# A splat and wavelet kernel: the front of tile 0 and the order of the convolution stage laid out anew

## What was changed

It replaces three tables for each axis (exponents and two bilinear weights) by one of exponents and a small one of ratios, with the other factor multiplied into the opacity. GpSimd makes products 1 to 3 and VectorE the others; VectorE makes the low halves of products 11, 15 and 17. The normalisation's scale is one power of a variance scaled beforehand. The order of turns and pixel halves in tile 0 is laid out anew. In the convolution stage the moments of images 2 and 3 move behind the first last tap of image 1, GpSimd normalises the whole right half of image 2, a subband transfer goes from ScalarE's queue back to SyncE's, the last GELU group of image 1 moves ahead of the last high half of image 2, and the bias of the very last group is written to its bank ahead of the matmuls, so that its GELU is one instruction. The diff, cut:

```diff
 
 
+NEVER = -1e34
+
+
 def profile_tables(blocks, width, start, pixel):
 
     first = (PATCH - K) // 2
-    arg = np.zeros((P, blocks, width + 1), np.float32)
-    w0 = np.zeros((P, blocks, width), np.float32)
-    w1 = np.zeros((P, blocks, width), np.float32)
+    arg = np.full((P, blocks, width + 1), NEVER, np.float32)
+    part = np.zeros((P, blocks), np.float64)
     for p in range(P):
         for k in range(blocks):
+            part[p, k] = shift(pixel(p, k)) - np.floor(shift(pixel(p, k)))
             for h in range(width + 1):
-                y = start[k] + h + shift(pixel(p, k))
-                n = int(np.floor(y)) - first
+                n = int(np.floor(start[k] + h + shift(pixel(p, k)))) - first
                 if 0 <= n < K:
                     arg[p, k, h] = -0.5 * (-5.0 + 10.0 * n / (K - 1)) ** 2
-                if h < width:
-                    w0[p, k, h] = (1 - (y - np.floor(y))) * (0 <= n < K)
-                    w1[p, k, h] = (y - np.floor(y)) * (0 <= n + 1 < K)
-    return [t.reshape(P, -1) for t in (arg, w0, w1)]
+    return arg.reshape(P, -1), part
...
                 inverse[np.arange(C), s, dc, dr, np.arange(C)] = 0.5 * sign
+    argy, party = profile_tables(NA, NRW, [r[0] for r in ROWS], lambda p, a: RB * a + p // CB)
+    argx, partx = profile_tables(NJ, NCW, [c[0] for c in COLS], lambda p, j: CB * j + p % CB)
+    both = ((1 - partx)[:, :, None] * (1 - party)[:, None, :]).reshape(P, CH)
     parts = [np.eye(P, dtype=np.float32)]
-    parts += profile_tables(NA, NRW, [r[0] for r in ROWS], lambda p, a: RB * a + p // CB)
-    parts += profile_tables(NJ, NCW, [c[0] for c in COLS], lambda p, j: CB * j + p % CB)
-    parts += [(-2.0 / PIX * (k == 0)).astype(np.float32)[:, None], np.full((P, 1), -0.5, np.float32)]
+    parts += [(-2.0 / PIX * (k == 0))[:, None], np.full((P, 1), -0.5), np.full((P, 1), GN_EPS / XS ** 2)]
+    parts += [argy, argx, party / (1 - party), partx / (1 - partx), both]
     parts += [inverse.reshape(P, P), edge_table()]
-    return np.ascontiguousarray(np.concatenate(parts, axis=1))
-
-
-CONST_W = P + NA * (3 * NRW + 1) + NJ * (3 * NCW + 1) + 2
+    return np.ascontiguousarray(np.concatenate([t.astype(np.float32) for t in parts], axis=1))
+
+
+TABLES = P + 3
+CONST_W = TABLES + NA * (NRW + 1) + NJ * (NCW + 1) + NA + NJ + CH
+LATER = GR * PATCH + 2 * P + 1 + EDGE_W
+POOL_PRODUCTS = 4
 
...
         x_sb = sb("x_sb", [P, PAIRS, H // 2 * W])
-        cst = sb("cst", [P, CONST_W])
...
 
-        FIRST_TURNS = {1: 3, 4: 4}
-        NEXT_TURNS = [{5: 0, 6: 1, 7: 2, 10: 3, 11: 4}, {12: 0, 13: 1, 14: 2, 16: 3, 17: 4},
+        FIRST_TURNS = {0: 3, 6: 4}
+        NEXT_TURNS = [{6: 0, 8: 1, 9: 2, 12: 3, 13: 4}, {12: 0, 13: 1, 14: 2, 16: 3, 17: 4},
                       {3: 0, 4: 1, 5: 2, 7: 3, 8: 4}, {}]
         TURN_WEIGHTS, FUSE_WEIGHTS = (3, 1), (3, 6)
         EXCHANGE, MOMENTS, MOMENTS_IN = (1, 6), (2, 9), (0, 3)
 
-        HI_AFTER = {0: [(0, 0)], 1: [(0, 1)], 2: [(0, 2)], 4: [(0, 3)], 6: [(0, 4)],
-                    11: [(1, 0)], 12: [(1, 1)], 13: [(1, 2)], 15: [(1, 3)], 16: [(1, 4)]}
-        LO_AFTER = {2: [(0, 0)], 3: [(0, 1)], 4: [(0, 2)], 6: [(0, 3)], 8: [(0, 4)],
-                    12: [(1, 0)], 13: [(1, 1)], 14: [(1, 2)], 16: [(1, 3)], 17: [(1, 4)]}
-        RIGHT_AFTER = 6
+        HI_AFTER = {4: [(0, 2)], 5: [(0, 3)], 9: [(0, 4), (1, 0)], 13: [(1, 1)], 14: [(1, 2)],
+                    16: [(1, 3)], 17: [(1, 4)]}
+        LO_AFTER = {4: [(0, 0), (0, 1)], 7: [(0, 2), (0, 3)], 12: [(0, 4), (1, 0)], 15: [(1, 1)]}
+        RIGHT_AFTER = 7
         POOL_RESULTS = 2
-        ACT_MOVES = (3, 2)
+        VECTOR_LO = (11, 15, 17)
         LOWER_TURN = NJ * HALF // RB // 4
...
                         sp.wait_ge((tpad_left, tpad_right)[t % 2], b - 1)
-                    for n in range(1 if (t, b) == ACT_MOVES else 2):
+                    for n in range(2):
                         subbands_move(sp, b, t, n)
...
             def normalise(q):
-                rstd, scale, bias = (gn1[:, 8 * q + n:8 * q + n + 1] for n in range(3))
-                mean, var, negm = (gn1[:, 8 * q + n:8 * q + n + 1] for n in (3, 4, 7))
+                scale, bias = (gn1[:, 8 * q + n:8 * q + n + 1] for n in (1, 2))
+                mean, var = (gn1[:, 8 * q + n:8 * q + n + 1] for n in (3, 4))
                 pool.wait_ge(var1, q + 1)
-                link(pool.tensor_tensor(rstd, var, mhalf, ALU.pow))
-                pool.tensor_scalar(scale, rstd, XS, None, ALU.mult)
-                pool.tensor_scalar(bias, mean, rstd, -XS, ALU.mult, ALU.mult).then_inc(scale1, 1)
+                pool.tensor_tensor(scale, var, mhalf, ALU.pow).then_inc(scale1, 1)
                 pool.wait_ge(scale1, q + 1)
+                pool.tensor_scalar(bias, mean, scale, -1.0, ALU.mult, ALU.mult).then_inc(bias1, 1)
                 if q:
                     pool.wait_ge(tr_done, TB)
+                else:
+                    kernel_lo(2)
+                pool.wait_ge(bias1, q + 1)
                 out_, in_ = norm_tile(q, 0, *((0, HALF) if q else (2 * NORM, 3 * NORM)))
                 pool.tensor_scalar(out_, in_, scale, bias, ALU.mult, ALU.add).then_inc(xh_pool, 1)
+
+            def mean_columns(q):
+
+                mean, negm = (gn1[:, 8 * q + n:8 * q + n + 1] for n in (3, 7))
                 pool.tensor_scalar(negm, mean, -1.0, None, ALU.mult)
                 pool.tensor_scalar(mom[:, MOM * q + MOM - 1:MOM * (q + 1)], mean, 0.5, None,
                                    ALU.mult).then_inc(negm_done, 1)
+
+            def kernel(n):
+
+                a, j = n // NJ, n % NJ
+                nr, nc_ = ROWS[a][1] - ROWS[a][0], COLS[j][1] - COLS[j][0]
+                dst = slot(n).rearrange("p (r c) -> p r c", c=nc_)
+                pool.tensor_tensor(dst, pool_rows[:, n, 0:nr].unsqueeze(2).to_broadcast([P, nr, nc_]),
+                                   gx[:, j, a, 0:nc_].unsqueeze(1).to_broadcast([P, nr, nc_]),
+                                   ALU.mult).then_inc(prod_pool, 1)
 
...
                     pool.wait_ge(tpad_right, B)
-                    pool.wait_ge(tpad_upper, 1)
                 else:
                     pool.wait_ge(res_done, b)
+                if b == 0:
+                    pool.memset(zero, 0.0)
                 link(columns_back(pool, b))
-                link(pool.tensor_scalar(k2, k2, mhalf, None, ALU.mult))
+                link(pool.tensor_scalar(k2, k2, mhalf, zero, ALU.mult, ALU.add))
                 pool.wait_ge(x1_in[b], 64)
...
             pool.tensor_tensor(ex, by_col(argx, NCW + 1), each(iv[:, :, 1, :], NCW + 1), ALU.mult).then_inc(argx_done, 1)
-            pool.wait_ge(ex_done, 1)
-            link(pool.tensor_tensor(tx, ex[:, :, :, 0:NCW], by_col(wx0, NCW), ALU.mult))
-            link(pool.tensor_tensor(gx, ex[:, :, :, 1:NCW + 1], by_col(wx1, NCW), ALU.mult))
-            link(pool.tensor_tensor(gx, gx, tx, ALU.add))
-            pool.wait_ge(opn_done, 1)
-            pool.tensor_tensor(gx, gx, each(ov, NCW), ALU.mult).then_inc(gx_done, 1)
+            for b in range(PB):
+                own, other = (ident[:, 64 * b + 32 * n:64 * b + 32 * (n + 1)].unsqueeze(2).to_broadcast([P, 32, 4])
+                              for n in range(2))
+                pool.tensor_tensor(spread[:, P * b:P * (b + 1)].rearrange("p (c k) -> p c k", k=4), own, other,
+                                   ALU.add).then_inc(spread_done, 1)
+            pool.wait_ge(prod_rows, 1)
+            pool.wait_ge(gx_done, 1)
+            kernel(1)
+            kernel(2)
+            kernel_lo(0)
+            kernel(3)
+            kernel_lo(1)
...
                 act.activation(first_negm, first_sum, ACT.Copy, scale=-1.0 / ACT_STATS).then_inc(first_step, 1)
+                kernel_hi(0)
+                kernel_hi(1)
                 act.wait_ge(first_step, 2)
                 act.activation(waste0, xs, ACT.Square, bias=first_negm,
                                accum_out=first_stats[:, 2:3]).then_inc(first_sq, 1)
 
-            first_pixels()
-
             def kernel_hi(n):
-                act.wait_ge(prod_done, n + 1)
+                if 0 < n < POOL_PRODUCTS:
+                    act.wait_ge(prod_pool, n)
+                else:
+                    act.wait_ge(prod_done, n - POOL_PRODUCTS + 2 if n else 1)
                 act.activation(kt[:, 0, KOFF[n]:KOFF[n + 1]], slot(n), ACT.Copy).then_inc(kt_hi_done, 1)
 
...
                     act.wait_ge(tr_done, TILES * TB)
-                if b == 2:
-                    act.wait_ge(dw_done, PARTS)
-                out_, in_, scale, bias = norm_subbands(b, 1, 0, HALF if b == 2 else PATCH)
-                act.activation(out_, in_, ACT.Identity, scale=scale,
-                               bias=bias).then_inc(tpad_upper if b == 2 else tpad_right, 1)
+                out_, in_, scale, bias = norm_subbands(b, 1)
+                act.activation(out_, in_, ACT.Identity, scale=scale, bias=bias).then_inc(tpad_right, 1)
 
             def tap0(b):
 
```

(179 more changed lines are left out.)

23 lines of the change are left out of this document (9 added, 14 removed).

## The program it belongs to

```python
# x: (4, 32, 96, 96) float32; _gn: per channel (x - mean) / sqrt(var + 1e-5)
x = x + _L0_conv_ref(_gn(x), sigma_x, sigma_y, opacity)
x = x + _L1_conv_ref(_gn(x), dw_w, dw_b, pw_w, pw_b, cv_w, cv_b)

# L0: each 48x48 patch is a sum of 2304 Gaussians, one for each pixel
    ax = jnp.linspace(-5.0, 5.0, K)                       # K = 21
    z = -0.5 * (xx2 / sx2 + yy2 / sy2)
    kernel = jnp.exp(z) / (2.0 * jnp.pi * jnp.sqrt(sx2 * sy2))
    kernel = kernel / kernel.max(axis=(1, 2), keepdims=True)
    kt = _grid_sample_translate(kp, tx, ty)               # bilinear, zeros outside
    weighted = colors * opacity[None, :, :]
    out = jnp.einsum('bpc,phw->bchw', weighted, kt)       # p = 2304 pixels
    out = jnp.clip(out, 0.0, 1.0)

# L1: Haar, depthwise 3x3, 1x1, 3x3, GELU, inverse Haar; 128 channels of 48x48
    ll, ch, cv, cd = _haar_dwt(x)
    t = _conv2d(t, dw_w, dw_b, groups=C4, pad=1)
    t = _conv2d(t, pw_w, pw_b, groups=1, pad=0)
    t = _conv2d(t, cv_w, cv_b, groups=1, pad=1)
    t = jax.nn.gelu(t, approximate=False)
    return _haar_idwt(ll2, ch2, cv2, cd2)
```

## The kernel as it stood

| what | before |
|---|---|
| median of 3 runs | 235.65 us |
| profiled execution: its time, its span | 235.25 us, 233.5 us |
| busy over the span: PE, DVE, ACT, POOL | 199.6, 187.7, 121.0, 123.5 us |
| moved by all transfers, slices of 5.84 us from 5.8 to 23.4 us | 229, 245, 215 GB/s |
| POOL low halves of products (L545), 10 and 8 | 14.8 and 13.5 us |
| 20 to 50.2 us: PE, DVE, ACT, POOL busy of 30.2 | 25.3, 27.3, 22.3, 29.3 us |
| 50.2 to 114 us: PE, DVE busy of 63.8 | 63.8, 52.6 us |
| 114 to 144 us: PE, DVE busy of 30.0 | 26.7, 29.3 us |
| 144 to 179.8 us: PE, DVE busy of 35.8; granted clock | 33.3, 31.8 us; 0.95 |
| VectorE's moments of images 2 and 3 (L1171 to L1176) | 136.46 to 139.77 us |

### Profiler output for the unedited kernel

The page is one execution under the profiler, slowest core; times in us unless marked ns, Lnnn a source line. Parts: engine busy times, 40 slices in busy tenths (PEclk is TensorE's granted clock), DMA queues, the critical chain, the costliest instruction groups (busy, mean ns, idle before and its releaser), DMA issues.

```text
span 233.5 us, 3447 instructions
## 1 busy us (share of the span) xinstructions
PE 199.6 (85%) x1329; PEld 127.2 (54%) x1329; DVE 187.7 (80%) x233; ACT 121.0 (52%) x231; POOL 123.5 (53%) x82
## 2 busy tenths in 40 slices
PE   0104888889999999999899995999996999999991
PEld 0003676558878988878544452444553445544450
DVE  1797988897299966999999999399999997625384
ACT  2436997620887639312599832772248422632231
POOL 0667999950910054000039994519996099993000
PEclk9999999999999999999999998899999999999999
DMA  7999600000006080000000599996522888249767
GB/s 186 229 245 215 141 3 0 0 3 11 4 8 206 8 192 8 0 0 3 0 1 3 79 218 248 215 222 128 121 51 52 203 152 152 51 104 211 190 182 177
DMA packets 12036, 24.62 MB, mean 105 GB/s; under 512 B 5602, under 2 KB 6644, under 8 KB 10996
## 3 DMA queue, kind: packets, MB, share of 16 engines
q1 hardware_dynamic: 8612, 19.18, 36.6%
q10 hardware_dynamic: 3408, 5.22, 9.8%
HBM read 6.11 MB, written 4.72 MB: 46 GB/s over the span
## 4 chain that ended last, share of the span: by engine, by line
PE 51%; DVE 25%; POOL 8%; ACT 8%; DMA 4%; SPq 2%; issue 1%; ACTq 0%; DVEq 0%
PE psum L949 25%; PE psum L1018 20%; DVE psum L1180 18%; POOL kt L545 7%; DMA x_sb<-in_x_dram 4%; PE psum L914 3%; ACT kt L774 2%; DVE xt_u L1203 2%; ACT psum L746 2%; SPq L435 1%; DVE small L1056 1%; DVE x_sb L1101 1%; ACT kt L673 1%; ACT xh_t L690 1%; PE psum L975 1%
## 5 line engine op out<-in xcount | busy, mean ns | idle before, releaser
L1018 PE MATMUL psum<-xt_u,cv_t 128*128 128x480 f16 (+1 forms) x540 | 106.3, 360 | 5.8 <-ACT xt_u L757 3.9
L1018 PEld LDWEIGHTS psum<-xt_u,cv_t 128*128 128x128 f16 x540 | 53.0, 99 | 58.5 <-issue 5.4
L949 PE MATMUL psum<-kt,xt_u 128*128 128x280 f16 (+14 forms) x648 | 76.2, 274 | 3.3 <-POOL kt L545 3.1
L949 PEld LDWEIGHTS psum<-kt,xt_u 128*128 128x128 f16 x648 | 59.0, 99 | 18.4 <-POOL kt L545 3.5
L1180 DVE SCALAR_TENSOR_TENSOR psum<-xh_t,dwc,psum 128x768 f32<-128x768 f32 (+1 forms) x36 | 64.7, 1820 | 4.4 <-ACT psum L746 3.7
L774 ACT ACTIVATE kt<-psum,small 128x10 f32<-128x10 f32 (+7 forms) x84 | 30.2, 447 | 41.2 <-PE psum L1018 40.5
L701 ACT ACTIVATE r_sb<-psum,small 128x480 f32<-128x480 f32 (+1 forms) x20 | 12.0, 636 | 27.4 <-PE psum L949 27.4
L1180 DVE SCALAR_TENSOR_TENSOR acc<-xh_t,dwc,acc 128x768 f32<-128x768 f32 (+1 forms) x12 | 21.7, 1838 | 3.2 <-ACT acc L746 2.9
L381 POOL TENSOR_TENSOR r_sb<-x_sb 128x1152 f32<-128x1152 f32 x2 | 5.3, 2637 | 30.4 <-DVE x_sb L1101 30.4
L593 POOL TENSOR_TENSOR hp<-kt 128x1152 f32<-128x1152 f32 x3 | 9.1, 3021 | 14.0 <-DMA kt<-kt 13.9
L914 PE MATMUL psum<-cst,xh_t 128*128 128x128 f32 x72 | 12.6, 301 | 4.3 <-DVE xh_t L1296 2.8
(11 more groups left out here) (133 smaller groups left out, 213.1 us busy)
## 6 DMA issues: line engine op xcount, KB each, us to landing
ht<-hp SPq DMA_DIRECT2D x15, 288.0 KB, 5.5
kt<-kt ACTq DMA_DIRECT2D x12, 288.0 KB, 5.0
r_sb<-x_sb SPq DMA_DIRECT2D x12, 288.0 KB, 6.9
out_dram<-r_sb SPq DMA_DIRECT2D x12, 288.0 KB, 4.5
x_sb<-in_x_dram SPq DMA_DIRECT2D x4, 576.0 KB, 13.9
x_sb<-in_x_dram SPq DMA_DIRECT2D x4, 288.0 KB, 6.0
x_sb<-in_x_dram SPq DMA_DIRECT2D x4, 192.0 KB, 7.7
cvw<-in_L_conv_cv_w_dram SPq DMA_DIRECT2D x1, 576.0 KB, 16.4
```

Of the source, the lines that this page charges most:

```text
L949: last = pe.matmul(o[:, lo - r0:hi - r0, c0:c1], xt[:, xs, t % 2, n, :], src[:, lo - ROWS[a][0]:hi - ROWS[a][0], :], start=(first and (xs, ...
L1018: last = pe.matmul(o[:, h0 - r0:h1 - r0, c0:c1], cv_t[:, ws, t, :], u[:, b % 2, us, h0 + dr:h1 + dr, c0 + dc:c1 + dc], start=(t == TAP_ORD ...
```

## Measured

Change in run time: -2.5%.

The kernel after takes 229.57 us (median of 4 runs, 229.32 to 229.73), the kernel before beside it 235.69 us: a ratio of 0.9745, with a 95% interval of 0.973 to 0.976. The profiled spans are 233.5 and 227.5 us, 6.0 us apart.

The account below looks back on a forecast made before the run. It took GpSimd's low halves, then TensorE, to bound tile 0, and VectorE's taps to limit the convolutions before images 2 and 3. 235.65 less 4.3 (front and tile 0), 2.8 (convolutions) and 0.6 (tail) gave 227.9 us, range 225.8 to 231.0.

Parts of the forecast that it names:

- the front's gain: Start through tile 0: tile 0 ends near 46 instead of 50.2 us, 4.3 us gained, carried through to the convolutions.
- The front up to the first turn: Before the first splat: image load 1.0 us earlier, single power 0.5, GpSimd perhaps 0.5 late; net 1.0 us.
- feared to be 0.5 us late: Front: GpSimd computes three products and two low halves before the power, which may reach it 0.5 us late.
- Tile 0: GpSimd's low halves finish near 43 us, then TensorE binds; tile 0 ends near 46, gain including front 4.3 us.
- TensorE's own time: Tile 0: 162 matmuls 19.2 us, with turns about 22.7, from about 22.5 on, plus 1 us of waits.
- This is carried through: Tile 0 to first convolution: TensorE busy 63.8 of 63.8 us, so the 4.3 us gain reaches the convolutions.
- The convolutions: Convolution stage: TensorE's waits of 2.62 and 1.90 us go; VectorE's taps limit images 2 and 3, so 2.8 of 4.5.
- The tail: After the convolutions: last GELU, 1.64 us in five pieces, becomes one; TensorE's inverse transforms cover part, 0.6 us gained.
- The feared slower end: GpSimd's products delay power and product ring some 3 us, later moments hold up image 2 by 3: about 237 us.

## Review

### Why the time was forecast rightly, and most of its parts were not

The forecast was 227.9 us with a range of 225.8 to 231.0, the measured time 229.57. That the total came so near is in part luck: at the first convolution matmul the front's gain was put 3.7 us too high (4.3 for 0.56), the convolutions' 2.4 too low (2.8 for 5.2) and the tail's 0.4 too high (0.6 for 0.2).

**The main cause.** Most of the gain of 6.1 us is the convolution stage's: VectorE's moments of images 2 and 3 moved behind image 1's first finished rows, ScalarE's half normalisation taken off, the last GELU of image 1 put earlier. With the convolution half of the change alone the kernel took 230.63 us against 235.74, with the front's half alone 235.35. In the traces the first convolution matmul came 0.56 us earlier, the last ended 5.79 earlier.

**The front up to the first turn: right.** It was put at 1.0 us and was 1.10. The load's last piece before the critical statistics landed 0.6 us earlier (1.0 forecast for the smaller table), VectorE's normalisation after the single power gained another 0.5, and GpSimd, feared to be 0.5 us late, reached the power in time, with 0.32 us of idling before it. How exactly 1.0 came true is chance: in the six traces with the new front the first turn began at 19.04 to 19.54 us, in the two with the old one at 20.14 and 20.44.

**Tile 0: right in kind, too small.** GpSimd finished its low halves at 43.1 us, as forecast (43), and tile 0's gain with the front was put at 4.3 us; inside tile 1 TensorE stood 5.7 us ahead. The mis-sized term is TensorE's own time: 22.7 us and 1 of waits were counted from 22.5 on, and it needed about 22 with its waits (50.2 less 5.7 less 22.47). Those terms add up to 46.2 us and a gain of 4.0, so the 4.3 was not quite their sum either. What the forecast left without a price were the three low halves moved to VectorE: they took 2.19, 1.38 and 1.49 us, 5.1 in all, beside GpSimd's own; what they take apart from these no run shows. VectorE ended tile 0's pixel and product work and took up the weights' scales at 43.95 us, no earlier than the 43.39 before.

**"This is carried through": the step that failed.** The forecast let tile 0's gain reach the convolutions whole. I took this from TensorE being busy for 63.8 of 63.8 us between tile 0 and them. That says that TensorE was the slowest, not by how much; of a lead of 5.7 us only 0.56 was left by 73 us. Two limits lay close behind TensorE. VectorE's column sums of tile 1 now met GpSimd's and took 5.0 instead of 1.3 us, TensorE waited 2.3 us for the pixels behind them, and its granted clock then fell to 0.50 from 68 to 70 us, and its matmuls up to 73.2 us took 1.6 us longer. And VectorE's queue held a wait for weight scales on two round trips through DRAM, 11 to 13 us each in the traces, the first of which starts only when VectorE is done with tile 0. A third, a wait of 0.9 to 1.0 us for GpSimd's normalised pixels, stood in every kernel with the new front. With GpSimd's column sums held back until VectorE's were done the kernel took 230.34 us; with VectorE's wait for the scales moved behind the pixels, 230.88; with both, 226.91. So neither alone brought the lead back, and both together brought most of it: between tile 1's exchange of statistics and tile 3's first pixels TensorE lost 1.0 us instead of 5.15, and the convolutions began at 111.67 instead of 114.51 us.

**The convolutions: too small, and the path half right.** The forecast added up the waits of TensorE that would go, 2.62 and 1.90 us, and cut the 4.5 to 2.8 because VectorE's depthwise taps would become the limit ahead of images 2 and 3. 5.2 us came. Ahead of image 2 the taps had been the limit already: in both kernels its first matmul comes 21.87 us after ScalarE's first tap of that image, and TensorE waits, 0.40 us before and 1.69 after. What counted was when that tap began, 146.87 instead of 150.57 us. Of these 3.70 us the front brought 0.56. Another 2.06 come from ScalarE's GELU group ahead of it, which ends earlier because image 1's last taps stand behind 1.0 us of moments instead of 3.3, and 1.08 from ScalarE's half normalisation of 0.89 us, which no longer stands between the two. Ahead of image 3 the taps did not become a limit: images 2 and 3 took 52.04 instead of 54.13 us, and the wait of 1.90 us within image 2 went in full. 2.06, 1.08 and 2.09 make the 5.2.

The moments of images 2 and 3 cost 3.3 us of VectorE before and take 1.0 where they stand now: a step on 2 elements for each partition fell from 2.03 to 0.16, as it no longer runs beside GpSimd's column sums. With the moments alone put back among image 1's taps the kernel took 232.86 us, 3.3 above the kernel after; TensorE then waited 2.94 us ahead of image 1, and its granted clock fell to 0.70 from 144 to 148 us. The forecast had no term for the clock. In the kernel before, behind the wait of 2.62 us, it was 0.57 in the same stretch, and image 1's 135 matmuls took 27.79 us, where half of the 270 takes 26.0. The half normalisation and the GELU order were not tried alone.

**The tail: too large.** 0.6 us were counted and 0.2 were won. The last GELU did fall from about 1.9 to 0.58 us; but TensorE's inverse transform, right behind the convolutions, and VectorE's additions and the stores after it kept nearly the same length, 6.7 instead of 6.9 us from the last convolution to the end.

**The feared slower end did not come.** It was that GpSimd's products delay the statistics' power and the moments' later end holds up image 2. GpSimd's products delayed nothing, and the moments' later end did not hold up image 2: its normalisation by GpSimd was done at 146.1 us and its first taps began at 146.87, before the change at 150.57.

The Trainium skill's page "SBUF — State Buffer", section "SBUF: two separate sides", says that a VectorE instruction with two SBUF inputs and a GpSimd one that reads SBUF exclude each other, and that whichever starts second is blocked until the first has ended. The trace agrees: GpSimd's column sum ran from 61.02 to 63.52 us, VectorE's, started at 61.58, ended at 64.03, which is 0.5 us after it, and took 0.65 alone.

### What to carry to other kernels

An engine that is busy all the time in a stretch passes on a gain only as far as the next limit's slack goes. List what else arrives just in time there, above all waits in the queue of the engine that feeds it, and round trips whose start the change does not move. When work is shifted in time, look at what it will now run beside; two-input VectorE work on SBUF data changed its cost here about fourfold (0.65 to 2.45 us) and thirteenfold (0.16 to 2.03 us) with GpSimd's place. Removed waits of the busiest engine are not a gain by themselves: look at what the next piece of work hangs on, here ScalarE's first tap of image 2. If undoing one suspected limit brings nothing, undo two before dropping either.

### What the runs showed of the hardware that was not expected

- GpSimd's scaling of 128x2304 float32 values took 6.1 us with one multiplication by a column and 2.27 us with a multiplication and an addition of a column of zeros, in every kernel that had it. It came with the change and stands in no chain that ended last; what it is worth was not tried.
- A column of 512 bytes, one value to a partition, took 6.7 to 8.8 us to land in DRAM, and its broadcast back to all partitions 3.4 to 5.1 us, when the DMA engines had almost nothing else to move.
- TensorE waited for 2.32 us and was busy for 0.85 and 0.83 us of two stretches of 2 us (64 to 68 us), and the next was granted 0.50, the lower of the two levels, 1.2 GHz. The four matmuls of the turn begun at 67.17 us took 1.11 us, where those at the full clock took 0.60 to 0.66. The Trainium skill's page "TensorE: Matmul & The Clock Gate", section "What's actually happening", has the same two levels and ties the lower one to idleness; the trace agrees.
